# Projection with fp16 parts of h and w_qkv under powers of two; rotation in halves for queries and keys

**Profile.** The page is one execution under the profiler, slowest core; times in us unless marked ns, Lnnn a source line. Parts: engine busy times, 40 slices in busy tenths (PEclk is TensorE's granted clock), DMA queues, the critical chain, the costliest instruction groups (busy, mean ns, idle before and its releaser), DMA issues. The chain is left out here.

```text
span 2780.3 us, 59063 instructions
## 1 busy us (share of the span) xinstructions
PE 2738.6 (98%) x24080; PEld 1307.8 (47%) x24080; DVE 2079.6 (75%) x2208; ACT 1689.2 (61%) x2207; POOL 508.6 (18%) x430
## 2 busy tenths in 40 slices
PE   8999999999999999999999989999999999999999
PEld 6888733333333333333333335455545554555554
DVE  5777789999999989999999997655555555555555
ACT  5677688898898999899999964221222222222222
POOL 4888701121112111212012211000000000000000
PEclk9999999999999999999999999999999999999999
DMA  5444548878688868888578763010101010101000
GB/s 172 133 109 112 144 119 191 199 167 172 148 195 190 187 134 191 189 186 182 137 161 193 150 160 121 31 46 1 46 1 46 1 46 1 46 1 46 1 16 16
DMA packets 221106, 304.94 MB, mean 110 GB/s; under 512 B 96560, under 2 KB 145712, under 8 KB 219312
## 3 DMA queue, kind: packets, MB, share of 16 engines
q0 software_dynamic: 42624, 155.21, 26.7%
q1 hardware_dynamic: 178224, 146.09, 18.8%
HBM read 111.97 MB, written 42.20 MB: 55 GB/s over the span
## 5 line engine op out<-in xcount | busy, mean ns | idle before, releaser
L1104 ACT ACTIVATE work<-pair_ps 128x1024 f32<-128x1024 f32 (+3 forms) x1152 | 1035.0, 966 | 77.0 <-PE pair_ps L984 70.9
L1331 DVE TENSOR_TENSOR powers<-work 128x2048 f32<-128x2048 f32 x404 | 905.5, 2283 | 70.6 <-ACT work L1104 61.9
L984 PE MATMUL pair_ps<-first_q,shared 128*32 128x512 f16 (+3 forms) x9216 | 634.7, 363 | 9.7 <-DVE ones L1187 4.1
L1004 PE MATMUL pair_ps<-powers,shared 128*32 128x512 f32 (+3 forms) x4608 | 554.3, 558 | 1.0 <-ACT work L1104 0.7
L984 PEld LDWEIGHTS pair_ps<-first_q,shared 128*32 128x32 f16 x9216 | 237.4, 97 | 611.8 <-issue 430.4
L1023 PE MATMUL pair_ps<-powers,ones 128*32 128x512 f32 (+3 forms) x3488 | 409.6, 546 | 0.0
L1676 ACT ACTIVATE shared<-ring,unscale 128x512 f32<-128x512 f32 x128 | 87.9, 687 | 508.4 <-PE ring L1582 508.4
L1596 PE MATMUL y_ps<-w_down,kept 128*128 128x512 f16 x1488 | 326.2, 379 | 0.0
L1174 POOL DMA_DIRECT2D power_sum<-powers x232 | 199.6, 895 | 670.6 <-DVE powers L1331 306.5
L1753 DVE SCALAR_TENSOR_TENSOR work<-ring,unscale,shared 128x512 f32<-128x512 f32 x128 | 95.9, 749 | 287.9 <-ACT shared L1676 283.7
L1596 PEld LDWEIGHTS y_ps<-w_down,kept 128*128 128x128 f16 x1488 | 145.5, 98 | 176.1 <-issue 4.0
(11 more groups left out here) (201 smaller groups left out, 3491.2 us busy)
## 6 DMA issues: line engine op xcount, KB each, us to landing
power_sum<-powers POOLq DMA_DIRECT2D x280, 512.0 KB, 5.6
shared<-qk_scr SPq DMA_DIRECT2D x128, 128.0 KB, 5.1
first_q<-qk_scr SPq DMA_DIRECT2D x128, 128.0 KB, 3.7
x_in<-in_x SPq DMA_DIRECT2D x32, 256.0 KB, 2.9
v_scr<-v_out SPq DMA_DIRECT2D x32, 256.0 KB, 2.5
qk_scr<-qk_round SPq DMA_DIRECT2D x32, 256.0 KB, 2.4
qk_scr<-qk_rest SPq DMA_DIRECT2D x32, 256.0 KB, 2.5
shared<-v_scr SPq DMA_DIRECT2D x32, 256.0 KB, 6.0
```

The source lines that it names most:

```text
L984: mm = pe.matmul(score_pair[g, u][r * D:(r + 1) * D, h, n0:], k_stack[i // BPC][:, hh, m0:m0 + D], q_stack[j % QBUF][:, hh, n0:], start=Tr ...
L1004: mm = pe.matmul(sums_pair[g, j][hh * D:(hh + 1) * D, 0, n0:], v_grp[:, i, hh * D:(hh + 1) * D], both(powers, st, POWBUF)[:, hh, n0:], sta ...
L1104: act.activation(half(squares, u, SQBUF)[:, :, n0:], score_pair[g, u][:, :, n0:], ACT.Square).then_inc(squares_ready, 1)
L1331: dve.tensor_tensor(pw[:, :, :], sq[:, :, :], sq[:, :, :], ALU.mult).then_inc(dve_powers, 1)
```

**Old kernel.**

| what | before |
|---|---|
| median of 3 runs | 2782.63 us (2782.54 to 2785.96) |
| the profiled execution, its span | 2782.03 us, 2780.3 us |
| busy share of the span: PE, DVE, ACT, POOL | 98%, 75%, 61%, 18% |
| 100 to 200 us: PE, PEld, DVE, ACT, POOL busy | 100.00, 82.80, 71.29, 71.17, 89.23 us |
| `hvar` (sums of squares, DVE), `hsum` (means' sums, DVE), one | 1219 ns, 1193 ns |
| `hmean` (DVE), `hstd` (ACT), `x_std` (ACT), `qk_round` (ACT), one | 135, 338, 310, 1218 ns |
| `cent` on POOL (L609), `hT_rest` on POOL (L602), one | 2845, 1313 ns |
| `wqkv_round` (ACT), `wqkv_rest` (DVE), 2048 columns, one | 1902, 2287 ns |
| first activation of `hT` starts | 17.54 us |
| last `v_out` of the phase starts | 332.79 us |

**Computes.**

```python
mod = (_silu(c) @ wmod).reshape(...)            # rows sa, ca, ga, sb, cb, gb
h = _layernorm(x, axis=-1) * (1 + ca) + sa      # 4096 x 512
proj = h @ w_qkv                                # 4096 x 1536, float32
q, k, v = jnp.split(proj, 3, axis=-1)
q = apply_rope(q, cos, sin)                     # [x1*c - x2*s, x1*s + x2*c]
k = apply_rope(k, cos, sin)
q = layernorm(q, ln_scale, ln_bias)             # per head, over 32
k = layernorm(k, ln_scale, ln_bias)
a = jnp.tril(jnp.einsum('bhnd,bhmd->bhnm', q, k) ** 4)
```

**Modification.**

`h` and `w_qkv` are multiplied by powers of two that are worked out in the kernel (from the largest value of each part of `w_qkv`, and from a bound on `h`), and their two parts are held in fp16. The products stay three for each. The powers are taken out again in `v_out`, and for queries and keys in the `eps` of the square root, which is now two activations. The first part of `w_qkv` is loaded ahead of the rows of `wmod`. Queries and keys are signalled, rotated on DVE and added on POOL in two halves. In DVE's order the sum for the means and the means stand ahead of the sums of squares.

```diff
-        hT_parts = [[sb(f"hT_{part}{i}", [P, KT, P], F32R) for part in ("round", "rest")] for i in range(2)]
+        hT_parts = [[sb(f"hT_{part}{i}", [P, KT, P], F16) for part in ("round", "rest")] for i in range(2)]
...
+                    sp.dma_start(raw[0][:, :, :], wqkv_v[0]).then_inc(raw_loaded[0], 16)
                     for n in range(2):
                         sp.dma_start(mod_early[n][:, :, :], wmod_v[n]).then_inc(early_loaded[n], 16)
-                    sp.dma_start(raw[0][:, :, :], wqkv_v[0]).then_inc(raw_loaded[0], 16)
...
+            def over_partitions(dst, rows):
+
+                pe.matmul(dst, ones[:, :], rows, start=True, stop=True).then_inc(sums_ready, 1)
+
+            def turn_x(t, par):
+
+                wait(pe, xn_ready, t + 1)
+                wait(pe, hT_ready, t)
+                for k in range(KT):
+                    mm = pe.transpose(xT_ps[:, k, :], xn[1 - par][:, k * P:(k + 1) * P], ident[:, :])
+                mm.then_inc(xT_ready, 1)
...
+                    pe.wait_ge(measured, 1)
+                    over_partitions(w_sums_ps[:, 0:1], row_max[:, 0:1])
                     pe.wait_ge(silu_done, 2)
                     for n in range(2):
                         pe.wait_ge(early_loaded[n], 16)
                         mod_row(early_ps[:, n, :], mod_early[n]).then_inc(mod_summed, 1)
+                    pe.wait_ge(measured, 3)
+                    over_partitions(h_sums_ps, row_max[:, 3:5])
+                    over_partitions(w_sums_ps[:, 1:2], row_max[:, 1:2])
...
+                begin = isinstance(s, int) and s == 0
+                if live(s + 1) and not begin:
+                    turn_x(s + 1, par)
...
+                        if begin and c == 1:
+                            turn_x(s + 1, par)
+                            pe.wait_ge(measured, 4)
+                            over_partitions(w_sums_ps[:, 2:3], row_max[:, 2:3])
+                        if begin:
...
-                        if c == 1:
+                        if c < 2:
                             mm.then_inc(qk_summed, 1)
-                        elif c == 2:
+                        else:
                             mm.then_inc(v_summed, 1)
...
             def split_w(c):
 
                 dve.wait_ge(w_rounded, c + 1)
-                dve.tensor_tensor(w_parts[1][:, :, c * E:(c + 1) * E], raw[c][:, :, :],
-                                  w_parts[0][:, :, c * E:(c + 1) * E].bitcast(F32), ALU.subtract).then_inc(w_split, 1)
+                dve.scalar_tensor_tensor(out=w_parts[1][:, :, c * E:(c + 1) * E], in0=raw[c][:, :, :], scalar=w_scale[:, c:c + 1],
+                                         in1=w_parts[0][:, :, c * E:(c + 1) * E], op0=ALU.mult, op1=ALU.subtract).then_inc(w_split, 1)
+
+            def measure(c):
+
+                dve.wait_ge(raw_loaded[c], 16)
+                dve.tensor_reduce(row_max[:, c:c + 1], raw[c][:, :, :].rearrange("p k n -> p (k n)"), axis=AX.X, op=ALU.max,
+                                  apply_absolute_value=True).then_inc(measured, 1)
+
+            def chained(op):
+
+                taken[0] += 1
+                op.then_inc(bound_step, 1)
+                dve.wait_ge(bound_step, taken[0])
+
+            def power_of_two(bound, power, scale):
+
+                chained(dve.tensor_scalar(power.bitcast(I32), bound.bitcast(I32), EXPONENT, None, ALU.bitwise_and))
+                chained(dve.reciprocal(scale, power))
+
+            def scale_w(c, summed):
+
+                dve.wait_ge(sums_ready, summed)
+                one = slice(c, c + 1)
+                chained(dve.tensor_scalar(w_bound[:, one], w_sums_ps[:, one], PART_TOP, TINY * PART_TOP, ALU.mult, ALU.max))
+                power_of_two(w_bound[:, one], w_power[:, one], w_scale[:, one])
+                assert taken[0] == W_SCALED[c]
+
+            def scale_h():
+
+                dve.wait_ge(sums_ready, 2)
+                chained(dve.tensor_scalar(h_sums[:, :], h_sums_ps, PART_TOP, None, ALU.mult))
+                chained(dve.tensor_scalar(h_bound[:, :], h_sums[:, 1:2], float(E) ** 0.5 * 1.01, h_sums[:, 0:1], ALU.mult, ALU.add))
+                chained(dve.tensor_scalar(h_bound[:, :], h_bound[:, :], TINY * PART_TOP, None, ALU.max))
+                power_of_two(h_bound[:, :], h_power[:, :], h_scale[:, :])
+                both = cols[:, 0:2, :].rearrange("p n k -> p (n k)")
+                chained(dve.tensor_scalar(both, both, h_scale[:, :], None, ALU.mult))
+                assert taken[0] == H_SCALED
+
+            def unscale():
+
+                chained(dve.tensor_tensor(v_unscale[:, :], h_power[:, :], w_power[:, 2:3], ALU.mult))
+                chained(dve.tensor_scalar(qk_both[:, :], w_scale[:, 0:2], h_scale[:, :], None, ALU.mult))
+                chained(dve.scalar_tensor_tensor(out=qk_eps[:, :], in0=qk_both[:, :], scalar=EPS, in1=qk_both[:, :], op0=ALU.mult, op1=ALU.mult))
+                assert taken[0] == UNSCALED
...
+                    measure(0)
+                    scale_w(0, 1)
+                    split_w(0)
                     dve.wait_ge(ident_ready, 2)
-                    for n in range(2):
-                        dve.wait_ge(mod_summed, n + 1)
-                        pick(n, early_ps[:, n, :], float(n))
-                    split_w(0)
+                    dve.wait_ge(mod_summed, 1)
+                    pick(0, early_ps[:, 0, :], 0.0)
+                    measure(1)
+                    dve.wait_ge(mod_summed, 2)
+                    pick(1, early_ps[:, 1, :], 1.0)
+                    dve.wait_ge(cols_ready, 2 * KT)
+                    dve.tensor_reduce(row_max[:, 3:5], cols[:, 0:2, :], axis=AX.X, op=ALU.max, apply_absolute_value=True).then_inc(measured, 1)
+                    scale_h()
+                    scale_w(1, 3)
                 if s == 0:
                     split_w(1)
+                    measure(2)
+                    scale_w(2, 4)
                     split_w(2)
+                    unscale()
...
-                    wait(dve, qk_summed, t + 1)
                     wait(dve, rope_loaded[odd], dmas(t, odd) + 16)
-                    wait(dve, rot_ready, t)
                     table = rope[odd]
-                    dve.tensor_tensor(rot_cos[:, :, :], qk_ps[odd][:, :, :],
-                                      table[:, 0:1, :].broadcast_to([P, QKH, D]), ALU.mult)
-                    dve.tensor_tensor(rot_sin[:, :, 0:HALF], qk_ps[odd][:, :, HALF:D],
-                                      table[:, 1:2, 0:HALF].broadcast_to([P, QKH, HALF]), ALU.mult)
-                    dve.tensor_tensor(rot_sin[:, :, HALF:D], qk_ps[odd][:, :, 0:HALF],
-                                      table[:, 1:2, HALF:D].broadcast_to([P, QKH, HALF]), ALU.mult).then_inc(parts_ready, 1)
+                    for half in range(2):
+                        own = slice(half * H, (half + 1) * H)
+                        wait(dve, qk_summed, t * 2 + (half + 1))
+                        wait(dve, rot_ready, t * 2 + (half - 1))
+                        dve.tensor_tensor(rot_cos[:, own, :], qk_ps[odd][:, own, :],
+                                          table[:, 0:1, :].broadcast_to([P, H, D]), ALU.mult)
+                        dve.tensor_tensor(rot_sin[:, own, 0:HALF], qk_ps[odd][:, own, HALF:D],
+                                          table[:, 1:2, 0:HALF].broadcast_to([P, H, HALF]), ALU.mult)
+                        dve.tensor_tensor(rot_sin[:, own, HALF:D], qk_ps[odd][:, own, 0:HALF],
+                                          table[:, 1:2, HALF:D].broadcast_to([P, H, HALF]), ALU.mult).then_inc(parts_ready, 1)
                     if final(t):
-                        dve.wait_ge(parts_ready, NB)
+                        dve.wait_ge(parts_ready, 2 * NB)
                         dve.wait_ge(cent_ready, NB - 1)
-                        dve.tensor_tensor(rot[:, :, :], rot_cos[:, :, :], rot_sin[:, :, :], ALU.add).then_inc(rot_ready, 1)
+                        dve.tensor_tensor(rot[:, :, :], rot_cos[:, :, :], rot_sin[:, :, :], ALU.add).then_inc(rot_ready, 2)
                 if live(s + 2):
                     t = s + 2
                     wait(dve, x_loaded[par], dmas(t, par) + 16)
                     wait(dve, xrstd_done, t)
                     dve.bn_stats(x_stats[:, :], x_in[par][:, :]).then_inc(xstat_done, 1)
+                if live(s - 1):
+                    t = s - 1
+                    wait(dve, rot_ready, t * 2 + 2)
+                    dve.tensor_reduce(hsum[:, :], rot[:, :, :], AX.X, ALU.add).then_inc(hsum_done, 1)
+                if live(s - 1):
+                    t = s - 1
+                    wait(dve, hsum_done, t + 1)
+                    wait(dve, cent_ready, t)
+                    dve.tensor_scalar(hmean[:, :], hsum[:, :], 1.0 / D, None, ALU.mult).then_inc(hmean_ready, 1)
+                    if final(t):
+                        dve.wait_ge(hmean_ready, NB)
+                        dve.tensor_tensor(cent[odd][:, :, :], rot[:, :, :],
```

(59 more changed lines are left out.)

5 lines of the change are left out of this document (3 added, 2 removed).

**Forecast.** TensorE was taken to bound the projection before, and a loop through GpSimd and ScalarE to hold the new steps at about 9.3 us: 2782.6 - 12 (steps) + 5 (start) - 1 (drain) = 2775 us, range 2766 to 2785.

**After the run.** The kernel needs nearly the same time, 0.21% more.

The kernel became slower: 2791.68 us (median of 16 runs) against 2784.54 us for the kernel before on the same chip, a ratio of 1.0021 with a 95% interval of 1.0014 to 1.0027, that is 4 to 7.5 us (5.9 by the ratio; the two medians lie 7.1 us apart). The prediction was 2775 us. The profiled execution has a span of 2788.2 us.

What follows compares the result with a forecast made beforehand.

Steps and rivals of the forecast that it cites:

- the gain of the steps: Projection: a step takes about 9.3 us instead of 9.71 us, 0.4 x 30 = 12 us saved.
- The fp16 matmul saves 0.6 us a step: Projection, TensorE: fp16 matmuls start every 0.216 us, not 0.23; a step needs about 0.6 us less, 9.1 us.
- A new loop over GpSimd and ScalarE holds the step at 9.3 us: Projection: rotated sum, hsum, hmean, hvar, roots, qk_round and rest close a loop of about 9.3 us with hand-overs.
- The start costs 5 us: Ahead of the projection's steps: measuring and scaling delay the first matmul and block 0's values, put at 5 us.
- both chains: Start: bound on h some 2 us, modulation rows some 3 us later; w_qkv's third part over 2.3 + 1.9 + 2.3 us.
- The drain loses or gains under 1 us, and was summed as a gain of 1: End of the projection, into attention: a change under 1 us either way; the sum has - 1.
- Attention and the MLP keep their length: Phases behind the projection: no change in their length, no term in the sum.
- The way to a slower kernel that had been named: Projection: loop stays at 9.7 us, as long as before, and start costs 8 us: 2790 us; chance of slower 0.11.

**Why the prediction was wrong.**

The main cause: the shorter steps were real but paid only for the start. Thirty-one steps gained 8.8 us; the measuring and scaling of `w_qkv` and `h` put the first block's values 8.8 us later, the drain into attention took 1.5 us more, and about 4.4 us were lost in attention and MLP, whose source is unchanged. Sixteen more instructions in TensorE's program, as many as the change adds, cost 4.2 us when they were put into the kernel before by themselves. The parts give 1.5 + 4.2 = 5.7 us; measured were 0.0021 of 2784.5, 5.9 us.

The forecast was 7.6 us less, so it missed by 13.5 us, and no single term made that: the start was 3.8 us too small, the gain of the steps 3.2 us too large, the drain off by 2.5 us, and attention and MLP by the 4.2 us that had been put at nothing (13.7 us together).

**The fp16 matmul saves 0.6 us a step.** Right: a matmul starts every 0.216 us where it was 0.233. With fp16 parts but the old order of work, TensorE was busy without a gap and a step took 9.105 us instead of 9.703.

**A new loop over GpSimd and ScalarE holds the step at 9.3 us.** Right in mechanism, a little short in size. The loop is VectorE's sum for the means, the means and the sum of squares, ScalarE's roots and rounding of queries and keys, GpSimd's rest of them and its next rotated sum. The trace shows each start as the one ahead of it ends; the turn is 9.43 us. The means took 0.29 to 0.44 us instead of 0.13, and the hand-overs were longer. Over 31 steps it gained 8.8 us and not 12. That the reordering is what holds it is shown by putting rotation in one piece and the old order back, with the fp16 parts kept: 0.33 us a step less, and about 6 us less in the kernel's time. The new order alone, in the f32r kernel, left the step at 9.709 us.

**The start costs 5 us.** Here the prediction failed by size: 8.8 us. It had named both chains, the bound on h with the later modulation rows and the third part of `w_qkv` behind the second, but gave them one sum of 5 us. The first chain put the first matmul 3.0 us later. The second stopped TensorE in block 0 for 0.87 us and 2.53 us, and after the second stop the granted clock was 0.50 (1.2 GHz) where it had been 1.00, so the next eight matmuls took 1.7 us more; that term was missing. A last part, 1.0 us or so, is the turning of block 1 and a sum over the partitions between queries and keys; the turning used to be done ahead of the first matmul. With the powers written in as constants the first values came 6.2 us earlier and attention began 7.1 us earlier (8.4 and 9.1 us in the same kernel with sixteen more instructions on TensorE, whose first matmuls had the 0.50 clock for 3.4 us instead of 6.8). No later step took any of it back, since each step waits for the one ahead.

**The drain loses or gains under 1 us, and was summed as a gain of 1.** It lost 1.5 us: from the last block's values to attention's start 23.3 us, before 21.8. The new order in the f32r kernel took 21.5 us, so the order alone doesn't do it; the cause stays open.

**Attention and the MLP keep their length.** This step failed by kind, and it is what turned a result near zero into a slower kernel. The kernel before with sixteen do-nothing instructions at the start of TensorE's program, in a wait it had anyway, took 1.0015 (1.0006 to 1.0024) of its time, 4.2 us more, while its attention phase began only 0.2 us later. In its trace, as in the changed kernel's, TensorE stands idle inside the MLP for 1.2 to 1.6 us at two places with nothing to wait for that the profile shows. With the same sixteen instructions, the kernel with constant powers went from 0.9969 to 0.9988. All five kernels with sixteen more have these gaps and the three without have none, so the longer program of TensorE is shown as their cause. Between marks ahead of and behind the gaps the changed kernel fell behind by 3.7 us in all, the kernel before with sixteen more by 2.9 us. The latter lost 1.5 us more in attention, where VectorE waited 3.9 us instead of 1.2 us for a DMA; in the changed kernel's trace that loss is made up by a gain elsewhere in attention.

What a longer program does there is argued, not shown. Each gap begins 5.2 to 5.7 us behind a jump back to the head of the MLP's loop, a jump that takes TensorE's sequencer 3.3 to 3.9 us with and without the sixteen; that points to the loading of instructions. But the packets of the instruction queue behind the first jump come at nearly the same distances in the kernel before (1.0, 4.1 and 7.9 us) and in the one with sixteen more (1.0, 4.4 and 7.9 us).

On this point the Trainium skill's page "Runtime: NRT & Kernel Launch", section "Instruction fetch mechanics", states that each engine refills a small instruction memory in blocks of 256 instructions from its own DMA queue, and that a taken branch to a block not at hand stalls it. By that rule the loop's jump can find its block borders elsewhere once sixteen instructions stand ahead of it; the trace agrees so far as the gaps follow the two taken branches of the MLP's loop and not the third, which isn't taken. The page also calls the cost of a border mostly hidden; behind these jumps 1.0 to 1.9 us were open, twice in each of five kernels.

The rest of what the changed kernel's trace lost behind the projection is 2.4 us at the end of attention, where TensorE waited 2.56 us for a 512 KB transfer that took 9.7 us instead of 6.7. Without the sixteen instructions, but with constant powers, the same wait stood in the trace of a kernel whose time was 0.9969 of the kernel before. So it needs no longer TensorE program; how many of a kernel's runs have it stays open, as each was traced once.

The way to a slower kernel that had been named was steps with no gain and a start of 8 us, 2790 us. The measured 2791.7 us lies beside that by luck: the steps did gain, and what took the gain away stood in the drain, attention and MLP.

**What to carry to other kernels.**

A one-time preparation that sits ahead of a pipeline bound by one engine is paid in full, so its chain has to be laid out instruction by instruction like a step's, with the waits that it leaves to the bound engine and the clock it loses in each. When the bound engine gets faster, look for the next loop, through all engines and across steps: a reordering that was free at 9.7 us a step cost 0.33 us at 9.1. And differences of 0.1 to 0.2% in a long program can come from the length of an engine's program alone: put as many idle instructions into the kernel before, ahead of its loops, before a small gain or loss is put down to the work that was changed. One trace of each kernel can also show a wait that the median of its runs doesn't have.

**What the runs showed of the hardware.**

- In f32r a 128x512 matmul started every 0.233 us and its weight load took 0.19 us; in fp16 0.216 us and 0.10 us. At the 0.50 clock both started every 0.43 us, so the gap between the types shows only at full clock.
- GpSimd's subtraction of the means (128x1024 in float32) took 2845 ns on average before and 1913 ns after, with the same shape and types. In the old order with fp16 parts it took 2840 ns again, in the new order with f32r parts 1919 ns. So it goes with the order and not with the type of the parts. In the new order it runs beside VectorE's reduction, before beside VectorE's tensor_tensor; which of the instructions beside it matters was not tried by itself.
- Sixteen idle instructions on one engine cost 4.2 us (1.7 to 6.7) in a kernel of 2784 us; their two gaps in the MLP lie more than 2,000 us after they were executed.
- A branch that jumps back at the end of a pass of the MLP's loop took TensorE's sequencer 3.3 to 3.9 us, one that went on 0.08 us, in all eight kernels. In three of them the matmuls went on without a gap; in the five with sixteen more instructions TensorE was idle for 1.0 to 1.9 us, beginning 5.2 to 5.7 us behind the jump.
- A 512 KB transfer issued by GpSimd landed after 6.6 to 6.7 us in two kernels, where a 1 MB load on another queue was issued 0.5 to 0.6 us behind it, and after 9.7 to 10.3 us in six, where that load was issued 0.2 to 0.4 us behind it.
